# Clearing a stage's semaphores inside the following stage of a nine-stage transformer layer

**Trace summary.** How to read it: one execution, slowest core, us unless ns; L and a number is a source line. 1 busy time by engine, 2 the same in 40 slices (tenths; PEclk the granted TensorE clock), 3 DMA queues, 4 the chain that set the end, 5 groups by cost and what they waited for, 6 DMA issues and landing times. The chain is left out here.

```text
span 4139.2 us, 83705 instructions
## 1 busy us (share of the span) xinstructions
PE 3936.2 (95%) x32796; PEld 1960.1 (47%) x32796; DVE 3361.0 (81%) x7098; ACT 2635.8 (64%) x3047; POOL 370.4 (9%) x268
## 2 busy tenths in 40 slices
PE   7899999999999999968999999999999997699998
PEld 5643333333333333555433333333333334588887
DVE  6799999999999996177999999999999943456664
ACT  2227777778777777541477777787778774244443
POOL 3400000000000000053000000000000000622222
PEclk9869999999999999977799999999999998599999
DMA  4641121122111100244012111111110114345552
GB/s 171 146 68 25 36 40 28 25 55 48 25 36 32 21 13 13 89 166 107 11 44 57 49 43 40 33 25 36 39 40 14 24 27 167 121 127 130 133 133 53
DMA packets 150332, 257.72 MB, mean 62 GB/s; under 512 B 22210, under 2 KB 77890, under 8 KB 149059
## 3 DMA queue, kind: packets, MB, share of 16 engines
q1 hardware_dynamic: 135938, 233.89, 22.0%
q0 software_dynamic: 14016, 18.62, 2.4%
HBM read 192.92 MB, written 80.61 MB: 66 GB/s over the span
## 5 line engine op out<-in xcount | busy, mean ns | idle before, releaser
L799 ACT ACTIVATE att_prob<-att_sT 128x1024 f32<-128x1024 f32 (+3 forms) x2304 | 2198.2, 954 | 838.1 <-PE att_sT L899 419.8
L825 DVE TENSOR_REDUCE att_part_max<-att_s_max 128x1 f32<-128x512 f32 x3584 | 2200.2, 685 | 53.6 <-PE att_s_max L884 44.1
L884 PE MATMUL att_s_max<-att_K,att_Q 48*128 48x512 f32 (+3 forms) x4608 | 1711.1, 452 | 44.7 <-DMA att_K<-k_dram 29.1
L899 PE MATMUL att_sT<-att_Q,att_K 50*128 50x512 f32 (+3 forms) x4608 | 1646.0, 432 | 0.0
L920 PE MATMUL att_o_acc<-att_prob,tok_b 128*17 128x256 f32 (+1 forms) x17408 | 1340.3, 380 | 1.1 <-ACT att_prob L799 1.1
L884 PEld LDWEIGHTS att_s_max<-att_K,att_Q 48*128 48x128 f32 x4608 | 734.6, 192 | 935.4 <-DVE att_part_max L825 607.1
L899 PEld LDWEIGHTS att_sT<-att_Q,att_K 50*128 50x128 f32 x4608 | 693.9, 185 | 122.3 <-issue 105.8
L920 PEld LDWEIGHTS att_o_acc<-att_prob,tok_b 128*17 128x17 f32 x17408 | 289.1, 95 | 683.7 <-issue 333.9
L822 DVE CUSTOM_DVE_ANT_0 att_masked_s<-att_s_max,mask_q 128x128 f32<-128x128 f32 (+3 forms) x1024 | 448.2, 487 | 88.4 <-PE att_s_max L884 70.0
L1577 PE MATMUL moe_ps<-moe_YT,Wh 128*128 128x512 f32 x912 | 288.6, 398 | 2.4 <-DVE moe_YT L1478 2.4
L1461 ACT ACTIVATE moe_h<-moe_ps 128x512 f32<-128x512 f32 x114 | 68.4, 600 | 186.7 <-PE moe_ps L1577 186.7
(11 more groups left out here) (195 smaller groups left out, 2848.8 us busy)
## 6 DMA issues: line engine op xcount, KB each, us to landing
att_Q<-q_dram SPq DMA_DIRECT2D x384, 128.0 KB, 3.9
moe_raw<-w_all SPq DMA_DIRECT2D x102, 384.0 KB, 3.4
att_K<-k_dram SPq DMA_DIRECT2D x192, 128.0 KB, 4.0
sorted_dram<-pads SPq DMA_DIRECT2D x40, 528.0 KB, 4.9
q_dram<-qkv_parts SPq DMA_DIRECT2D x32, 512.0 KB, 3.2
moe_block_in<-sorted_dram SPq DMA_DIRECT2D x19, 528.0 KB, 5.8
k_dram<-qkv_parts SPq DMA_DIRECT2D x16, 512.0 KB, 2.8
att_K<-k_dram SPq DMA_DIRECT2D x192, 32.0 KB, 1.9
```

What stands on the lines that cost most here:

```text
L799: nc.scalar.activation(prob[:, u % 2, 2 * p:2 * p + 2, off:CHUNK], sT[p][:, :, off:CHUNK], ACT.Exp, scale=DH ** -0.5).then_inc(exp_done, 1)
L825: nc.vector.reduce_max(part_max[:, n % 2, h, j, b:b + 1], bank[i % BANKS][:, 0:w], AX.X).then_inc(item_taken, 1)
L884: nc.tensor.matmul(out[:, 0:w], Q[MAX_ROWS, n % QSLOTS, h, j * P:(j + 1) * P], K[MAX_ROWS, slot, kh(h), 0:w], start=True, stop=True).then_ ...
L899: mm = nc.tensor.matmul(sT[p][:, h % 2, off:CHUNK], K[SCORE_ROWS, slot, kh(h), at:at + P], Q[SCORE_ROWS, n % QSLOTS, h, off:CHUNK], start= ...
```

**Old kernel.**

| | before |
|---|---|
| median of three runs | 4147.6 us (4144.23 to 4147.64) |
| the profiled execution's own time | 4141.06 us |
| its span in the profile | 4139.2 us |
| TensorE matmuls busy | 3936.2 us (95%) |
| VectorE busy | 3361.0 us (81%) |
| ScalarE busy | 2635.8 us (64%) |
| GpSimd busy | 370.4 us (9%) |
| mean granted TensorE clock | 0.946 |

**Computes.**

```python
h = _layernorm(x, axis=-1) * (1 + ca) + sa
x = x + ga * _L0_attn_ref(h, L0_attn_W_q, L0_attn_W_k, L0_attn_W_v, L0_attn_W_o)
h = _layernorm(x, axis=-1) * (1 + cb) + sb
x = x + gb * _L0_ffn_ref(h, ...)
# inside _L0_ffn_ref
x = x + _attention(_rmsnorm(x, g1), wq, wk, wv, wo)
x = x + _moe(_rmsnorm(x, g2), gate, w1, w2, w3)
```

**Change tried.** Each `Space` now keeps its semaphores on a stack of its own, apart from its buffers. When it is left, its buffers are given back as before, and its semaphores are put on a list. SyncE's program in the following block clears what is on the list and gives the semaphores back. The clears stand behind the opening loads of that block; in an output projection they stand behind all its token loads, and in the second one also behind its last store and the wait for it. A block at the very end clears what is left, those of the experts' stage.

```diff
+    ended = []
+
+    def clear_ended(sp):
+
+        while ended:
+            sems, holder = ended.pop()
+            for handle in sems:
+                sp.sem_clear(handle)
+            holder.close()
+
...
         def __enter__(self):
-            self.stack = ExitStack()
+            self.stack, self.sem_stack = ExitStack(), ExitStack()
             return self
 
         def __exit__(self, *a):
-            if a[0] is None:
-                with nc.Block() as block:
-
-                    @block.sync
-                    def _(sp):
-                        for handle in self.sems:
-                            sp.sem_clear(handle)
-
+            ended.append((self.sems, self.sem_stack))
             self.stack.close()
...
         def sem(self, name):
-            self.sems.append(self.stack.enter_context(nc.semaphore(f"{self.name}_{name}")))
+            self.sems.append(self.sem_stack.enter_context(nc.semaphore(f"{self.name}_{name}")))
             return self.sems[-1]
...
                     for pair in range(1, NCH // 2):
                         load_tables(sp, pair)
+                    clear_ended(sp)
                     by_pairs(sp, period, NCH // 2)
...
                     load_k(MAX_AT, k_max_in, 1, 0)
                     load_k(SCORE_AT, k_score_in, 1, 0)
+                    clear_ended(sp)
                     for step in steps:
...
                         sp.wait_ge(placed, 16 * NCH)
+                    clear_ended(sp)
                     if keep is not None:
...
                     sp.dma_start(ids[:, :], token_ids).then_inc(w_in, 16)
+                    clear_ended(sp)
                     for e in range(2):
                         sp.dma_start(raw[:, e * WC:(e + 1) * WC], w_all[e]).then_inc(raw_in, 16)
...
                     for b in range(1, AHEAD):
                         load_rows(b)
+                    clear_ended(sp)
                     for n in range(LAST):
...
             experts("moe", tok_rows, Wh, Wl, table, counts, idx, gain_b)
+        with nc.Block() as block:
+
+            @block.sync
+            def _(sp):
+                clear_ended(sp)
```

**After the run.** The edit hardly moved the run time (-0.4%).

The change makes the kernel faster. In its first comparison it took 4127.7 us (median of five runs, 4126.38 to 4134.43) against 4144.84 us before: 17.1 us less, ratio 0.996 with an interval of 0.9947 to 0.9973. The predicted 4137.1 us lies above every run of the change so far, and the range began at 4131 us.

The account below looks back on a forecast made before the run. The eight clearing blocks were taken to lie on the path to the end, with attention at TensorE's pace: 4147.6 less 13.5 removed, plus 2.4 coming back and 0.6 allowed for the rest, gives 4137.1 us, range 4131 to 4142 us.

Parts of the forecast that it names:

- the eight at 13.5 us: Clearing blocks between stages, where nothing overlaps them: 0.8 + 2.0 + 2.4 + 1.0 + 1.9 + 2.9 + 1.0 + 1.5 = 13.5 us removed.
- Two of them: Blocks of the second projection, 1.9 us by likeness to the first, and dispatch, 1.5 us for 24 semaphores.
- one place where the moved clears hide behind nothing: Second output projection: attention's 38 clears stand behind the wait for the last store, so about 2.4 us come back.
- the clears that move to other places: In SyncE's stream in attention, experts, projections and dispatch: mostly hidden by long waits or slack; 0.6 us allowed.
- The step that failed: Whole kernel: 4147.6 - 13.5 + 2.4 + 0.6 = 4137.1 us, with a range of 4131 to 4142 us.
- inside attention the kernel goes at TensorE's pace: Attention stages: TensorE sets the pace there, and the change does nothing.
- The way to slower: Stage starts: pauses overlapped needed instructions or clock, late store or weight load stops engines; 4149 us; chances 0.28 within 0.2%, 0.03 slower.
- the opposite rival: Experiments' theory B, not in the prediction: after pauses the clock returns sooner, gain truly 17 us or more; no chance given.

**Why the prediction had the mechanism right and the time wrong.**

**The main cause.** Between two stages every engine stood still while SyncE cleared the finished stage's semaphores. The change removed eight such pauses of together 14.0 us, as the stage ends of the two traces show. That a pause is worth its length was shown from the other side: with each semaphore cleared twice in those blocks, the blocks took 13.6 us more and the kernel 13.3 us more (4157.59 against 4144.32 us).

**What the pauses consist of.** The forecast read each from GpSimd's drain to SyncE's event and put the eight at 13.5 us; read in that way they were 13.6 us, and 14.0 us from the stage's last event. Two of them it had estimated from blocks like them, at 1.9 and 1.5 us, and they were 2.0 and 1.6 us. With blocks put back that clear nothing, a block took 0.3 us, so the clears are most of the cost: the blocks behind the attention stages, with 38 clears each, took 2.4 and 2.9 us, which is 0.06 to 0.07 us a clear.

**What comes back.** The forecast found one place where the moved clears hide behind nothing, the end of the second output projection, behind the wait for the last store, and gave it 2.4 us. That was met: from VectorE's drain to SyncE's it took 4.2 us before and 6.6 us after, and 4.2 us again when the clears were put ahead of the last stores. The stage grew by 0.9 us more at its other end, where TensorE's first 16 products took 5.33 us in place of 4.34 us, with the granted clock at 0.50 for longer. The forecast had no term for that. For the clears that move to other places it allowed 0.6 us. No run shows that term by itself. With every clear made twice in the new places, the kernel was 4.8 us slower than the change by the medians and 6.5 us by the means, and 4.0 us of it stand where the clears hide behind nothing, in that output projection and in the last block. The other 0.8 to 2.5 us are not clear of the scatter.

**The step that failed** is the last one, "4147.6 - 13.5 + 2.4 + 0.6 = 4137.1" (the time before, less the pauses, plus what comes back and what is allowed for the rest), and the range of 4131 to 4142 us around it. Two things were wrong in it. The first is its starting point, the median of three runs: the mean of 58 runs of the kernel before is 4144.1 us, so it was 3.5 us too high. The second is the size of the net gain, 10.5 us: a first comparison of the two kernels measured 17.1 us and a second 13.5 us. The mean of the change's 11 runs is 4129.8 us, 14.3 us under the mean of the 58. The terms that stand in both traces of the change, 14.0 - 2.4 - 0.9, make 10.7 us.

The other 3.6 us are not located. They are more than chance is likely to give: single runs of either kernel scatter by 3.3 us (standard deviation), so a difference of means of 11 and 58 runs is good to about 1.1 us. The traces can't hold them. The two traced executions of each kernel are only 11.3 us apart, close to the terms, since those of the change (4134.43 and 4132.37 us) were 3.6 us slower than its mean. A surplus of this size stood in two other kernels with the clears moved. These are their gains by the means, beside the terms read from their own traces (the pauses gone, less what came back): with bare blocks put back 12.3 us against 14.0 - 3.0 - 2.3 = 8.7 us, and with the clears ahead of the last stores 16.0 us against 14.0 - 0.9 = 13.1 us. With every moved clear made twice there was none, 7.2 us against 14.0 - 4.9 - 1.8 = 7.3 us. Whether the surplus is TensorE's clock stays open. The mean granted clocks, 0.9464 in the change's 11 runs and 0.9447 in 53 runs of the kernel before, don't settle it: most of the pauses were spent at 0.50, so leaving them out raises the mean by itself.

**Why the range was too narrow.** The forecast said that inside attention the kernel goes at TensorE's pace and the change does nothing there. The traces bear the second half out, but not that the stage takes one time. It starts with the granted clock at 0.50, and the moment at which that rises to 1.00 moved between 107 and 125 us after the start from one stage and execution to the next. The stage then takes 1542.1 to 1549.4 us. That is up to 7 us for each of two stages, half of the whole effect, and the forecast's range counted none of it. It showed in the runs: 4124.38 to 4134.43 us for the change, 4135.49 to 4149.94 us for the kernel before.

**The way to slower.** The forecast's rival was that the pauses overlapped something that the next stage needs anyway, so that the time would be 4149 us. The kernel wasn't slower, but part of this happened. The 0.9 us at the start of the second output projection is one piece. The first output projection is the other. In three of four traces in which no block stood ahead of it, the load of its weights took 4.1 to 4.4 us to land, and the stage took 56.4 to 57.2 us. In the four traces in which a block did, the load took 2.7 to 2.8 us and the stage 54.1 to 54.6 us. What made the load slower was not tested. In the fourth trace without a block the load took 2.8 us, the granted clock stayed at 1.00 over the first 20 us, and the stage took 52.6 us.

That shorter pauses would bring the clock back sooner was the opposite rival. The kernel with doubled clears speaks against it for longer pauses, as it lost 13.3 us to blocks that took 13.6 us longer, and nothing beyond. The one stage of 52.6 us speaks for it where the pause is gone, so it is not ruled out as a part of the gain.

**What to carry to other kernels.**

A stretch between two barriers in which no engine works costs its full length whatever the share of the busiest engine in the whole span, and its price can be read straight from the drains and events of its blocks. Housekeeping put into an idle engine's stream is free only where that engine has a wait behind it; behind the last wait of a stage it costs what it cost before, so put it ahead of the last stores. Before a gain of a few tenths of a per cent is forecast or measured, find out how much one stage moves between executions: here that scatter was half as wide as the gain, and three runs weren't enough even for the starting point.

**What the runs showed of the hardware.**

At the start of an attention stage TensorE was busy nearly all the time and was still granted 0.50 of its clock, that is 1.2 of 2.4 GHz. Here is the first attention stage of the kernel before, from 10 to 118 us after its start: length, TensorE's busy time and matmuls, granted clock, DMA share, GB/s.

```profile
181.00:289.00 108.00, 107.53 (x286) 0.50 0.72 95
```

In the sixteen stages traced the rise came 11 to 26 us after the first products with the values. Between the earliest rise and the latest, 17.6 us apart, the stage grew by 7.3 us. The Trainium skill, TensorE: Matmul & The Clock Gate, section "What's actually happening", describes a gate with two states, half and full rate, which activity releases. The two levels agree with the traces, which show 0.50 and 1.00 and values between only in the stretch of a change. As to the release the measurement decides: TensorE was busy in 107.53 of the 108 us above and stayed at 0.50, up to 118.6 us after the stage's start.

A vanished pause did not keep the clock up at the second output projection. Behind the pause of 3.0 us the first eight transposes of the second output projection took 1.94 us and its first 16 products 4.34 us:

```profile
3461.52 1.94 PE L1060 MATMUL out_ps<-ident_f,tok_a 128*128 128x128 f32 x8 [5.52 <-ACTq L1007]
...
3465.96 4.34 PE L1077 MATMUL out_ps<-out_W,out_aT 128*128 128x256 f32 x16
```

With the pause gone the transposes still ran at the full clock, 1.06 us, and then it fell, and the products took 5.33 us:

```profile
3453.91 1.06 PE L1066 MATMUL out_ps<-ident_f,tok_a 128*128 128x128 f32 x8 [2.73 <-ACTq L1013]
...
3458.22 5.33 PE L1083 MATMUL out_ps<-out_W,out_aT 128*128 128x256 f32 x16
```

The transposes took 0.88 us less, but TensorE then waited longer for the projection's weights (1.48 us in place of 0.73 us), and the products took 0.99 us more. The second trace of the change has the same, 1.06 and 5.36 us. At the first output projection the clock went either way once the pause was gone: it fell at once in one trace of the change, and in the other it held 1.00 over the first 20 us, where the same 16 products took 3.62 us.
